# One product for both 42-row rests of the inner layer, and half of the first stream's second product behind the second stream's first

**Profiler page.** One profiled execution on the slowest core, in us unless ns is written; L12 is line 12 of the kernel. 1 busy time (PEld: TensorE's weight loads), 2 busy tenths in 40 slices (PEclk: granted clock), 3 DMA queues, 4 the chain that ended last, 5 costly groups with the idle time before them and its releaser, 6 DMA issues.

```text
span 2275.5 us, 37002 instructions
## 1 busy us (share of the span) xinstructions
PE 1768.2 (78%) x10760; PEld 1406.3 (62%) x10760; DVE 1415.7 (62%) x4185; ACT 847.9 (37%) x2211; POOL 767.4 (34%) x671
## 2 busy tenths in 40 slices
PE   7587754116647588998899898888899989889888
PEld 6565654115425466776676676666677667667666
DVE  2368876773116687567558548547756755854864
ACT  2232211001201157247247337425724723732742
POOL 1023221302742275035126216305503512620630
PEclk8588775556878799999999999998999999999999
DMA  6264413102544410010010010040001001001001
GB/s 222 89 192 138 140 53 114 38 0 77 110 79 163 156 44 20 19 39 20 20 39 20 20 39 20 11 132 3 20 19 39 20 20 39 20 16 42 20 11 47
DMA packets 127204, 132.32 MB, mean 58 GB/s; under 512 B 33069, under 2 KB 117761, under 8 KB 125985
## 3 DMA queue, kind: packets, MB, share of 16 engines
q1 hardware_dynamic: 84768, 79.35, 11.5%
q10 hardware_dynamic: 36096, 42.08, 5.3%
q0 software_dynamic: 6144, 8.52, 2.3%
HBM read 82.51 MB, written 47.42 MB: 57 GB/s over the span
## 4 chain that ended last, share of the span: by engine, by line
PE 47%; DVE 9%; issue 5%; ACT 4%; POOL 0%; ACTq 0%; DVEq 0%; POOLq 0%
PE layer_bank L124 12%; PE layer_bank L125 10%; PE layer_bank L126 10%; PE layer_bank L1994 4%; PE layer_bank L1981 4%; PE layer_bank L1967 4%; ACT layer_scores L1819 2%; PE layer_bank L1890 2%; DVE layer_o L1645 1%; PE layer_bank L1908 1%; DVE layer_ss L1607 1%; DVE layer_along_t L1574 1%; DVE layer_scores L1575 1%; DVE layer_scores L1576 1%; PE layer_bank L1918 1%
## 5 line engine op out<-in xcount | busy, mean ns | idle before, releaser
L1509 POOL TENSOR_TENSOR layer_along_t<-layer_along_t,layer_scores 128x1024 f32<-128x1024 f32 x64 | 174.1, 2720 | 377.6 <-DVE layer_scores L1576 372.4
L1819 ACT ACTIVATE layer_scores<-layer_scores,layer_nmax 128x256 f32<-128x256 f32 (+1 forms) x512 | 239.9, 474 | 64.6 <-DVE layer_nmax L1672 64.6
L1672 DVE CUSTOM_DVE_ANT_0 layer_scores<-layer_bank,layer_mask 128x256 f32<-128x256 f32 (+1 forms) x512 | 169.8, 387 | 50.3 <-PE layer_bank L1967 44.9
L124 PE MATMUL layer_bank<-layer_wqkv_high,layer_hT 128*128 128x512 f32 x384 | 158.8, 413 | 33.1 <-DVE layer_wqkv_low_r L1561 24.4
L1981 PE MATMUL layer_bank<-keep_ident,layer_scores 128*128 128x128 f32 x896 | 134.4, 291 | 52.7 <-DVE layer_o L1646 24.4
L1846 ACT ACTIVATE layer_scores<-layer_bank,layer_b_g 128x512 f32<-128x512 f32 x96 | 66.0, 688 | 286.0 <-PE layer_bank L126 286.0
L124 PE MATMUL layer_bank<-layer_hT,layer_w_high 128*128 128x512 f32 (+1 forms) x384 | 153.1, 399 | 15.8 <-DVE layer_oT L1660 15.8
L1981 PEld LDWEIGHTS layer_bank<-keep_ident,layer_scores 128*128 128x128 f32 x896 | 100.4, 146 | 96.3 <-issue 35.0
L126 PE MATMUL layer_bank<-layer_wqkv_high,layer_oT 128*128 128x512 f32 x384 | 154.2, 402 | 0.0
L125 PE MATMUL layer_bank<-layer_wqkv_low_r,layer_hT 128*128 128x512 f32 x384 | 153.7, 400 | 0.0
L125 PE MATMUL layer_bank<-layer_oT,layer_w_high 128*128 128x512 f32 (+1 forms) x384 | 152.3, 397 | 0.0
(11 more groups left out here) (300 smaller groups left out, 4537.7 us busy)
## 6 DMA issues: line engine op xcount, KB each, us to landing
layer_y<-y SPq DMA_DIRECT2D x18, 512.0 KB, 4.0
mlstm_m<-running_max SPq DMA_DIRECT2D x8, 1024.0 KB, 9.4
layer_along_t<-x SPq DMA_DIRECT2D x16, 512.0 KB, 4.4
y<-layer_o ACTq DMA_DIRECT2D x16, 512.0 KB, 4.3
out<-layer_along_t ACTq DMA_DIRECT2D x16, 512.0 KB, 5.3
expert_rows<-router_row ACTq DMA_DIRECT2D x8, 528.0 KB, 4.6
nrm_ctx<-ctx SPq DMA_DIRECT2D x8, 512.0 KB, 7.1
nrm_x<-x SPq DMA_DIRECT2D x8, 512.0 KB, 7.8
```

The costliest lines, as they stand in the source:

```text
L124: nc.tensor.matmul(out, wh, dh, start=start, stop=False)
L1509: nc.gpsimd.tensor_tensor(T1[i][:], T1[i][:], T2[i], ALU.add).then_inc(*roped.up())
L1672: ins = nc.vector.tensor_tensor_reduce(SM[k % RB][:, c, own, :], psum[:, own, :], mask[:, own, :], -1.0, 3.0e38, ALU.add, ALU.min, nmax[k ...
L1819: ins = nc.scalar.activation(x, x, ACT.Exp, bias=nmax[k % RB][:, c:c + 1], scale=-1.0, accum_out=den[k % RB][:, c:c + 1])
```

**Starting point.**

| | before |
|---|---|
| median of 3 runs | 2278.57 us (2275.17 to 2282.2) |
| the profiled execution, its time and its span | 2277.21 us, 2275.5 us |
| TensorE matmul busy | 1768.2 us, 78% |
| VectorE, ScalarE, GpSimd busy | 62%, 37%, 34% |
| mean granted TensorE clock | 0.874 |
| in the chain that ended last | TensorE 47%, VectorE 9%, issue 5%, ScalarE 4% |

**Computes.**

```python
HID = int(256 * 4 * 2 / 3)                        # 682
h = (h - mu) / jnp.sqrt(var + 1e-05) * lg + lb    # normalised tokens, width 256
h = h @ w1 + b1                                   # w1: 256 x 1364
a, g = jnp.split(h, 2, axis=-1)                   # 682 and 682 columns
h = a * jax.nn.gelu(g, approximate=False)
x = x + h @ w2 + b2                               # w2: 682 x 256
```

**Change tried.** The columns of `w1` lie in the chip in another order: five full parts of `a`, five full parts of `g`, and then one block of 106 columns, of which 0 to 63 hold the 42 rest columns of `a` (and 22 others that nobody reads) and 64 to 105 the 42 of `g`. One product makes both rests into one bank; the GELU reads partitions 64 to 105 and writes 0 to 41. The load of `w1` becomes four transfers a layer. The list of products is 160 long. `times_w2` of stream 0 is cut in two: two of its four token tiles are made where all four were, the other two after stream 1's `times_w1`.

```diff
...
+FULL = (MH - 1) * P
+WIDE = P // 2 + TAIL
...
-        Wqkv, Wo, W1, W2 = (weight(n, shape) for n, shape in (("wqkv", [KD, 3 * INNER]), ("wo", [PAIRS_H, D]), ("w1", [KD, 2 * HID]), ("w2", [MH, D])))
+        Wqkv, Wo, W1, W2 = (weight(n, shape) for n, shape in (("wqkv", [KD, 3 * INNER]), ("wo", [PAIRS_H, D]), ("w1", [KD, 2 * FULL + WIDE]), ("w2", [MH, D])))
...
-        hidden_groups = lambda s, ms: [((n, s, m), w) for m in ms for n, w in (("g", "S"), ("a", "V"))]
+        hidden_groups = lambda s, ms: [((n, s, m), w) for m in ms for n, w in (("g", "S"), ("a", "V")) if m < MH - 1 or n == "a"]
...
-        w2_groups = lambda s: [(("w2", s, g), "V") for g in range(NT // 2)]
-        groups += hidden_groups(0, HIDDEN_PARTS[2] + HIDDEN_PARTS[3]) + nT_groups(1) + w2_groups(0) + hidden_groups(1, range(MH))
+        w2_group = lambda s, g: [(("w2", s, g), "V")]
+        groups += hidden_groups(0, HIDDEN_PARTS[2] + HIDDEN_PARTS[3]) + nT_groups(1) + w2_group(0, 0) + hidden_groups(1, range(MH)) + w2_group(0, 1)
...
-        groups += w2_groups(1)
+        groups += w2_group(1, 0) + w2_group(1, 1)
...
+        tail_gelu = Sig(R.sem("tail_gelu"), STREAMS)
+        gate_rows = lambda m: slice(0, P) if m < MH - 1 else slice(P // 2, WIDE)
...
-                    sp.dma_start(W1[2][:], A["L1_ffn_w1"][l].rearrange("(k p) n -> p k n", p=P)).then_inc(win["w1"], 16)
+                    w1 = A["L1_ffn_w1"][l].rearrange("(k p) n -> p k n", p=P)
+                    for to, at, n in ((0, 0, FULL), (FULL, HID, FULL), (2 * FULL, FULL, P // 2), (2 * FULL + P // 2, HID + FULL, TAIL)):
+                        sp.dma_start(W1[2][:, :, to:to + n], w1[:, :, at:at + n]).then_inc(win["w1"], 16)
...
-                        sp.dma_start(tile[0:TAIL, MH - 1:MH], b1[(MH - 1) * P:HID].rearrange("(p m) -> p m", m=1), allow_slow_non_contiguous=True).then_inc(win["small"], 16)
+                        sp.dma_start(tile[gate_rows(MH - 1) if half else slice(0, TAIL), MH - 1:MH], b1[(MH - 1) * P:HID].rearrange("(p m) -> p m", m=1), allow_slow_non_contiguous=True).then_inc(win["small"], 16)
...
-                            v.wait_ge(*ring.moved(t, ("g", s, m)))
+                            v.wait_ge(*(ring.moved(t, ("g", s, m)) if m < MH - 1 else tail_gelu.at(t, s + 1)))
...
-                        def new_y(s):
-                            v.wait_ge(*yb2.at(t, s + 1))
-                            for g in range(NT // 2):
-                                name, part = ("w2", s, g), slice(2 * g, 2 * g + 2)
-                                v.wait_ge(*ring.ready(t, name))
-                                nc.vector.tensor_tensor(Z[s][:, part, :], ring.bank(name)[:].rearrange("p (t d) -> p t d", t=2), O[s][:, part, D:2 * D], ALU.add)\
-                                    .then_inc(*ring.out(name))
-                            v.wait_ge(*x3_in[s].at(t, 16))
-                            v.wait_ge(*ring.moved(t, ("w2", s, NT // 2 - 1)))
-                            nc.vector.scalar_tensor_tensor(out=X3[s], in0=Z[s], scalar=tg[:, 0:1], in1=X3[s], op0=ALU.mult, op1=ALU.add).then_inc(*fin.up())
+                        def new_y(s, g):
+                            if g == 0:
+                                v.wait_ge(*yb2.at(t, s + 1))
+                            name, part = ("w2", s, g), slice(2 * g, 2 * g + 2)
+                            v.wait_ge(*ring.ready(t, name))
+                            nc.vector.tensor_tensor(Z[s][:, part, :], ring.bank(name)[:].rearrange("p (t d) -> p t d", t=2), O[s][:, part, D:2 * D], ALU.add)\
+                                .then_inc(*ring.out(name))
+                            if g:
+                                v.wait_ge(*x3_in[s].at(t, 16))
+                                v.wait_ge(*ring.moved(t, name))
+                                nc.vector.scalar_tensor_tensor(out=X3[s], in0=Z[s], scalar=tg[:, 0:1], in1=X3[s], op0=ALU.mult, op1=ALU.add).then_inc(*fin.up())
...
-                        new_y(0)
+                        new_y(0, 0)
...
+                        new_y(0, 1)
...
-                        new_y(1)
+                        new_y(1, 0)
+                        new_y(1, 1)
...
-                        act.wait_ge(win[name], l * 16 + 16)
+                        per = 64 if name == "w1" else 16
+                        act.wait_ge(win[name], l * per + per)
...
-                            act.wait_ge(*ring.ready(t, ("g", s, m)))
+                            name = ("g" if m < MH - 1 else "a", s, m)
+                            gate = gate_rows(m)
+                            act.wait_ge(*ring.ready(t, name))
...
-                            nc.scalar.activation(GL[n % RB][0:r, :], ring.bank(("g", s, m))[0:r, :], ACT.Gelu, bias=bg[0:r, m:m + 1])\
-                                .then_inc(*ring.out(("g", s, m)))
+                            nc.scalar.activation(GL[n % RB][0:r, :], ring.bank(name)[gate, :], ACT.Gelu, bias=bg[gate, m:m + 1])\
+                                .then_inc(*(ring.out(name) if m < MH - 1 else tail_gelu.up()))
...
-                        for x in (sq, root, probs, o_high, n_high, hid_high, ring.emptied["S"]):
+                        for x in (sq, root, probs, o_high, n_high, hid_high, tail_gelu, ring.emptied["S"]):
...
-                                r = P if m < MH - 1 else TAIL
-                                for name, at in (("g", HID), ("a", 0)):
+                                r = P if m < MH - 1 else WIDE
+                                for name, at in (("g", FULL), ("a", 0)) if m < MH - 1 else (("a", FULL),):
...
-                        def times_w2(s):
+                        def times_w2(s, g):
...
-                            for g in range(NT // 2):
-                                bank = ring.take(pe, t, ("w2", s, g))
-                                for i in (2 * g, 2 * g + 1):
-                                    for m in range(MH):
-                                        r = P if m < MH - 1 else TAIL
-                                        mm = split_matmul(nc, bank[:, i % 2 * D:(i % 2 + 1) * D],
-                                                          (HH[s][0:r, m, i * P:(i + 1) * P], hidden(s, m, True)[0:r, i * P:(i + 1) * P]),
-                                                          [x[0:r, m, :] for x in W2[0:2]], start=(m == 0), stop=(m == MH - 1))
-                                mm.then_inc(*full())
+                            bank = ring.take(pe, t, ("w2", s, g))
+                            for i in (2 * g, 2 * g + 1):
+                                for m in range(MH):
+                                    r = P if m < MH - 1 else TAIL
+                                    mm = split_matmul(nc, bank[:, i % 2 * D:(i % 2 + 1) * D],
+                                                      (HH[s][0:r, m, i * P:(i + 1) * P], hidden(s, m, True)[0:r, i * P:(i + 1) * P]),
+                                                      [x[0:r, m, :] for x in W2[0:2]], start=(m == 0), stop=(m == MH - 1))
+                            mm.then_inc(*full())
...
-                        times_w2(0)
+                        times_w2(0, 0)
...
+                        times_w2(0, 1)
...
-                        times_w2(1)
+                        times_w2(1, 0)
+                        times_w2(1, 1)
...
```

**Effect.** About level: a run takes 0.28% less time than it did.

| | before | after |
|---|---|---|
| median of 20 runs each | 2279.87 us (2273.99 to 2283.71) | 2272.89 us (2266.71 to 2278.49) |
| ratio, 95% interval | | 0.9972 (0.9962 to 0.9982) |
| the profiled execution, its time and its span | 2277.21 us, 2275.5 us | 2276.31 us, 2274.6 us |
| mean granted TensorE clock | 0.874 | 0.863 |

The kernel is faster by 7 us, 0.3%, where 22 us had been forecast. The two profiled executions differ by only 0.9 us, because the phases ahead of the layer phase, which the change does not touch, took longer in this one: the first transfer of the layer phase is issued at 784.13 us before and at 791.39 us after. From the first product of the first turn to the end it is 2275.5 - 801.7 = 1473.8 us before and 2274.6 - 808.7 = 1465.9 us after, 7.9 us less, close to the 7.0 us between the medians.

A forecast was written before the change was run, and what follows sets the result against it. TensorE was taken to set the pace in the feed-forward stage. Eight turns of 2.7 us were summed to 21.8 us, two 2 us terms cancelled: 2278.6 - 21.8 = 2257 us, 8 in 10 between 2250 and 2265 us.

The forecast's parts named there:

- One product less in each stream: Feed-forward stage: six matmuls, 1.4 us, fewer per stream; stream 1 gains 2.0 us a turn, stream 0 0.7 us.
- The GELU exposed in the first stream: Stream 0, before its second product: the GELU of 0.69 us enters the chain, leaving 0.7 us gained a turn.
- The clock as the way to no gain: Denser stage lowers the clock in the turn's rest: 2.8 us a turn, 2279 us; within 0.3% had 0.05.
- The wait at the start of a turn: Turn's first product: the wait for the last addition, 8.7 us in all, goes; 2 us of it counted.
- The four transfers of `w1`: Start of the first layer: three more transfers of `w1` delay it by an estimated 2 us.

The follow-up runs named there:

- the longest wait: The kernel before, with the high part of stream 0's last hidden part copied by ScalarE three times instead of once: 2303.35 us, ratio 1.0094.

**Why the prediction was wrong.**

**The main cause.** The change lengthens TensorE's wait ahead of the first stream's second product from 1.5 to 2.2 us, and in seven of eight turns TensorE's granted clock falls to half (1.2 GHz) within 0.1 to 1.2 us after that product has started. Its first half, 5.1 us at full clock, then takes 6.6 or 8.1 us. That costs 25.0 - 8.2 = 16.8 us of the 25.0 us which the change gains in eight turns. The proof is the changed kernel with eight matmuls whose results nobody reads put into this wait: full clock in every turn, and 2252.3 us, against 2272.9 us of the changed kernel and about 2280 us of the one before.

**One product less in each stream** was right. Forecast were 2.0 us a turn for the second stream and 0.7 us for the first; the turn with the clock at full shows 3.13 us, of which 0.72 us lie ahead of the first stream's second product and 2.41 us behind it, somewhat more than forecast. (8 x 2.7 us is 21.6 us, not the 21.8 us of the sum, which changes nothing.) The product of 106 columns costs what one of 42 does: the matmuls of both start 0.23 us apart.

**The GELU exposed in the first stream** was right too. The forecast said that the GELU, no longer covered by a second product, takes back 0.7 us of the 1.4 us saved, and that the wait grows; by these terms 1.5 us become 2.2 us, and 2.2 us were measured. Here is the step that failed: the longer wait was booked as a harmless remainder, 1.4 us saved less 0.7 us lost. What it does to the clock of the matmuls behind it has no term in the sum, and it cost 16.8 us.

**The clock as the way to no gain** named the right quantity with the wrong cause. The prediction feared that a denser stage would lower the clock in the rest of the turn. The rest of the turn did not change: the seven stretches between the feed-forward stages take 821.9 us before and after, and 821.6 us with the wait filled. In that kernel, the densest of all, the clock of the feed-forward stage was 1.00 in every turn. It is the pause, not the density, that is paid for: the kernel before, with nothing but its wait lengthened from 1.5 to 2.2 us by a copy of ScalarE, lost 13.4 us, of which the delay itself is 5.2 us. With the wait put back to 1.5 us by making the first stream's rests from two products again, the clock stayed full in all eight turns and the kernel took 2261.2 us, faster than with the shorter list of matmuls. The Trainium skill has this in "TensorE: Matmul & The Clock Gate", section "HAM oscillation — how this bites in real kernels": there a wait for a DMA between bursts of matmuls throttles TensorE, so that each next burst starts slow, and the loss is half of the throttled time. On the loss the trace agrees: 37.4 us at half clock behind this wait in the eight turns would cost 18.7 us by that rule, an estimate, and 16.8 us were measured. On the start it differs: here the burst began at full clock, and the fall came up to 1.2 us into it.

**The wait at the start of a turn**, from which 2 us were hoped for by the ring of 160, hardly changed: 8.7 us in six turns before, 6.5 us in five after with one more of 1.8 us that has no such releaser. The reading behind this term was wrong from the start. In the kernel before, 162 products are 20 rounds of eight and two more, so a turn's first product takes the bank of the last product but one. Its addition was long over when TensorE started, and only the second product needed the bank of the last addition:

```profile
1902.30 0.69 DVE L1720 TENSOR_TENSOR layer_o<-layer_bank,layer_o 128x512 f32<-128x512 f32 x1 [2.86 <-PE layer_bank L126]
1907.33 0.69 DVE L1720 TENSOR_TENSOR layer_o<-layer_bank,layer_o 128x512 f32<-128x512 f32 x1 [4.34 <-PE layer_bank L126]
...
1908.61 0.49 PE L124 MATMUL layer_bank<-layer_wqkv_high,layer_hT 128*128 128x512 f32 x1 [1.32 <-DVE layer_o L1720]
```

With 160 products it needs neither, and the gap stayed, so the releaser that the profile names was misleading in both kernels. TensorE's queue has the branch of its loop in that place; that the branch holds it was not tried.

**The four transfers of `w1`**, booked with an estimated 2 us, cost nothing that shows: ScalarE begins on `w1` 17.8 us after the phase's first transfer was issued before the change, 17.7 us after it.

**Left open** is what decides in which turns the clock falls, and how far into the product. In one profiled execution of each kernel, nearly equal waits gave it in seven of eight turns (changed kernel, 2.2 us) and in three of eight (kernel before with one more copy, 2.2 us); 2.8 us gave it in seven; 1.5 us gave it in no turn of either kernel that has this wait. In all 17 falls the price went with the moment: at the product's start or up to 0.5 us behind it the half level lasted 3.4 us, from 0.8 us on it lasted 6.8 us. That is why the longest wait, whose falls all came early, cost less in a turn (1.5 us) than some of the shorter ones (3 us).

**What to carry to other kernels.**

When a change takes matmuls away ahead of a wait, the idle time it leaves can have a second price: the clock of the matmuls behind it. Compare the granted clock of the stage, turn by turn, before and after, not only its busy times, and treat a pause that grows past what the kernel has so far borne at full clock as a possible cost of several times its growth: here 0.7 us more cost 1.5 to 3 us. Where the pause cannot be closed, matmuls in it whose results nobody reads, or leaving a superfluous product where it hides the pause, can be faster than the shorter program.

**What the hardware showed that was not expected.**

A wait that grew by 0.7 us cost up to 3 us a turn: the half product behind it took 5.1 us at full clock, 6.6 us with 3.4 us of half clock in it, and 8.1 us with 6.8 us of it. The clock fell not in the wait but 0.1 to 1.2 us after the matmuls had started again. Eight matmuls whose result nobody reads, 1.9 us of TensorE's time a turn, made the whole kernel about 20 us faster than the same kernel without them.
